# Score banks handed out one at a time in a causal attention stage

## The edit

Each slot gets a first bank (`bank_at`) from a running count over four banks: slots of group 0, whose tiles have at most 512 columns, take one bank, all others two. For each slot the program works out which earlier slot last held one of its banks (`freed_by`), and TensorE waits for that slot to be scaled, in place of slot `s - 2`. VectorE reads just as many banks as the slot fills. The order of the instructions on each engine is not touched.

```diff
--- before.py
+++ after.py
@@ -568,6 +568,7 @@
 SM_SCALE = 1.0 / HD ** 0.5
 NU = B * H
 NTB = 3
+SBANKS = 4
 NPAIR = 6
 HALF = P // 2
 NTOP = 32
@@ -648,6 +649,14 @@
             second = SECOND_WORK + (k0 + kn) // 2 if ends_tile(s) else 0
             pace.append(pace[-1] + SLOT_WORK + kn + second)
 
+        bank_at, freed_by, held_by, bank = {}, {}, {}, 0
+        for s, (n, k0, kn) in enumerate(slots):
+            width = 1 if tiles[n][1] == 0 else SBANKS // 2
+            bank_at[s] = bank
+            freed_by[s] = max(held_by.get(i, -1) for i in range(bank, bank + width))
+            held_by.update({i: s for i in range(bank, bank + width)})
+            bank = (bank + width) % SBANKS
+
         def row_free(s):
             n, k0, kn = slots[s]
             u, q, r = tiles[n]
@@ -866,7 +875,7 @@
                 at_k0 = (QUAD * q + r) * P + P - 1 - k0
                 f = factor[u % 2]
                 f = f[:, at_k0::-1] if at_k0 == kn - 1 else f[:, at_k0:at_k0 - kn:-1]
-                nc.vector.tensor_tensor_reduce(out=rows[q][:, r, k0:k0 + kn], in0=ps[:, 2 * (s % 2):2 * (s % 2) + 2, :].rearrange("p a b -> p (a b)")[:, 0:kn],
+                nc.vector.tensor_tensor_reduce(out=rows[q][:, r, k0:k0 + kn], in0=ps[:, bank_at[s]:bank_at[s] + -(-kn // G), :].rearrange("p a b -> p (a b)")[:, 0:kn],
                                                in1=f, scale=1.0, scalar=top[:, (s - 1) % NTOP:(s - 1) % NTOP + 1] if k0 else 0.0,
                                                op0=ALU.mult, op1=ALU.max, accum_out=top[:, s % NTOP:s % NTOP + 1]).then_inc(scaled, 1)
 
@@ -923,13 +932,13 @@
                 u, q, r = tiles[n]
                 if s == first_slot[u]:
                     pe.wait_ge(qk_in[u % 2], 16 * LOADS * (u // 2 + 1))
-                if s >= 2:
-                    pe.wait_ge(scaled, s - 1)
+                if freed_by[s] >= 0:
+                    pe.wait_ge(scaled, freed_by[s] + 1)
                 for i, k in enumerate(range(k0, k0 + kn, G)):
                     wd = min(G, k0 + kn - k)
                     for a in range(0, P, QW):
                         at = (QUAD * q + r) * P + a
-                        last = mm(ps[a:a + QW, 2 * (s % 2) + i, 0:wd], qx[u % 2][:, at:at + QW], kx[u % 2][:, k:k + wd], start=True, stop=True)
+                        last = mm(ps[a:a + QW, bank_at[s] + i, 0:wd], qx[u % 2][:, at:at + QW], kx[u % 2][:, k:k + wd], start=True, stop=True)
                 last.then_inc(s_psum, 1)
 
             def wait_for_rows(c):
```

## The computation

```python
# x: (4, 2048, 256), 16 heads of 16; xn = layernorm(x)
R = abs(pos[:, None] - pos[None, :])
R_hat = (1.0 + exp(v)) / (1.0 + exp(v - w * R))          # per head
scores = relu(einsum('bhqd,bhkd->bhqk', q, k)) * R_hat
scores = where(causal, -inf, scores)
attn = softmax(scores / sqrt(16), axis=-1)
ctx = einsum('bhqk,bhkd->bhqd', attn, v)
x = x + ctx @ Wo + bo + ffn(xn)
```

## Baseline

| | |
|---|---|
| time, median of 3 runs | 3824.33 us (3824.33 to 3826.51) |
| the profiled execution's own time | 3819.74 us |
| its span | 3817.9 us |
| PE busy | 3611.7 us (95%) |
| DVE busy | 2769.0 us (73%) |
| ACT busy | 1655.8 us (43%) |
| POOL busy | 846.5 us (22%) |
| mean granted TensorE clock | 0.991 |

### Profiler output for the unedited kernel

One profiled execution on the slowest core, in us unless ns is written; L12 is line 12 of the kernel. 1 busy time (PEld: TensorE's weight loads), 2 busy tenths in 40 slices (PEclk: granted clock), 3 DMA queues, 4 the chain that ended last, 5 costly groups with the idle time before them and its releaser, 6 DMA issues. The chain is left out here.

```text
span 3817.9 us, 122938 instructions
## 1 busy us (share of the span) xinstructions
PE 3611.7 (95%) x51200; PEld 2270.9 (59%) x51200; DVE 2769.0 (73%) x5593; ACT 1655.8 (43%) x3138; POOL 846.5 (22%) x1486
## 2 busy tenths in 40 slices
PE   7999999999999999989999999999999999999998
PEld 4555555555555555556666666666666666666666
DVE  4444444444444443279999999999999999999996
ACT  3222222222222222136666655665565555655655
POOL 1333333333333333311111111111111111111110
PEclk9999999999999999989999999999999999999999
DMA  3111100111011000232222222223222223222221
GB/s 104 34 33 33 33 32 29 33 33 33 27 33 33 27 25 28 64 94 66 68 67 69 69 69 80 77 77 91 65 80 75 78 74 90 62 79 80 80 77 39
DMA packets 111304, 223.33 MB, mean 58 GB/s; under 512 B 8160, under 2 KB 85472, under 8 KB 102624
## 3 DMA queue, kind: packets, MB, share of 16 engines
q1 hardware_dynamic: 110816, 216.19, 19.3%
HBM read 165.70 MB, written 50.47 MB: 57 GB/s over the span
## 5 line engine op out<-in xcount | busy, mean ns | idle before, releaser
L807 ACT ACTIVATE probs<-ps_attn 128x512 f32<-128x512 f32 x2176 | 1182.1, 595 | 808.1 <-PE ps_attn L955 806.0
L973 PE MATMUL ps_attn<-probs,vx 128*32 128x128 f32 x17408 | 831.6, 277 | 15.3 <-issue 11.1
L955 PE MATMUL ps_attn<-ident,rows 64*128 64x64 f32 x17408 | 785.5, 230 | 29.0 <-issue 14.7
L878 DVE TENSOR_SCALAR rows<-rows,row_max 128x1664 f32<-128x1664 f32 (+15 forms) x1024 | 801.3, 783 | 0.0
L955 PEld LDWEIGHTS ps_attn<-ident,rows 64*128 64x128 f32 x17408 | 639.9, 139 | 257.0 <-issue 138.9
L800 POOL TENSOR_SCALAR_AFFINE_SELECT rows<-rows 128x128 f32<-128x128 f32 x1024 | 302.2, 295 | 1809.3 <-DVE rows L878 1809.3
L441 DVE TENSOR_TENSOR act<-ps,silu_w 128x512 f32<-128x512 f32 x256 | 175.2, 689 | 641.2 <-POOL silu_w L238 641.2
L973 PEld LDWEIGHTS ps_attn<-probs,vx 128*32 128x32 f32 x17408 | 460.1, 110 | 226.2 <-issue 21.6
L238 POOL TENSOR_TENSOR silu_w<-silu,weightT 128x512 f32<-128x512 f32 x256 | 339.2, 1325 | 1066.1 <-ACT silu L312 1065.3
L869 DVE CUSTOM_DVE_ANT_0 rows<-ps_attn,early 128x640 f32<-128x640 f32 (+7 forms) x512 | 452.0, 883 | 29.4 <-PE ps_attn L932 29.1
L869 DVE CUSTOM_DVE_ANT_0 rows<-ps_attn,factor 128x640 f32<-128x640 f32 (+7 forms) x512 | 452.2, 883 | 16.7 <-PE ps_attn L932 16.4
(11 more groups left out here) (105 smaller groups left out, 2952.6 us busy)
## 6 DMA issues: line engine op xcount, KB each, us to landing
early<-table SPq DMA_DIRECT2D x32, 1024.0 KB, 19.3
factor<-table SPq DMA_DIRECT2D x32, 1024.0 KB, 19.1
q_parts<-early SPq DMA_DIRECT2D x96, 128.0 KB
k_parts<-early SPq DMA_DIRECT2D x96, 128.0 KB
early<-q_parts SPq DMA_DIRECT2D x32, 384.0 KB
early<-k_parts SPq DMA_DIRECT2D x64, 192.0 KB
qx<-q_parts SPq DMA_DIRECT2D x32, 384.0 KB
kx<-k_parts SPq DMA_DIRECT2D x64, 192.0 KB
```

The costliest lines, as they stand in the source:

```text
L807: nc.scalar.activation(dst, src, func, scale=scale).then_inc(t_read, 1)
L878: nc.vector.tensor_scalar(row, row, 0.0, top[:, s % NTOP:s % NTOP + 1], ALU.max, ALU.subtract).then_inc(row_done, 1)
L955: last[h] = nc.tensor.transpose(bank_of("half", (j, h))[:, at:at + HALF], rows[q][own, r, k * P:(k + 1) * P], ident[own, own])
L973: last = mm(ps[a * QW:(a + 1) * QW, ACC, q * P:(q + 1) * P].rearrange("p (h c) -> p h c", h=2), vx[u % 2][:, k, :], probs_of(c, a), start= ...
```

## Measured

About level: a run takes 0.3% less time than it did.

With the change the kernel takes 3812.9 us (median of 7 runs, 3809.47 to 3817.9) against 3824.33 us before (median of 7, 3819.54 to 3827.92): a ratio of 0.997, 95% interval 0.9959 to 0.9981, so about 11.4 us less.

What follows compares the result with a forecast made beforehand. VectorE was taken to bound the attention stage, so only its idle time could go: half of 6.5 us ahead of the 128x640 form, 3824.3 - 3.3 = 3821 us, range 3805 to 3830.

Steps and rivals of the forecast that it cites:

- the case given the most weight: Whole kernel: time stays within 0.2% of the kernel before; chance 0.60.
- faster, 0.29: Whole kernel: time falls by more than 0.2%; chance 0.29, against 0.11 for slower.
- VectorE sets the pace in the attention stage: Attention stage: VectorE is busy 293.50 of 300 us, TensorE 275.90; only VectorE's idle time can be taken away.
- TensorE's wait moves two slots back and its length is not gained: Behind the short group: TensorE arrives about 1.3 us sooner at tile 8's second slot and waits about 1.3 us longer.
- everything behind stays at its time: Slots after tile 8's second slot: they keep their times, since that slot still waits for the fourth tile.
- The gain is half of the 6.5 us of idle time ahead of the 128x640 form: Slot right behind the short group: half of VectorE's 3.7 + 2.8 = 6.5 us idle is saved, 3.3 us.
- the waits of 0.60 and 1.25 us: TensorE's waits for VectorE ahead of the short group's second and fourth tiles; 118 us over 64 units if all alike.
- The waits ahead of the 128x768 form stay: Behind the slot where order is restored: VectorE's largest idle share, 12.8 us for one such form, is out of reach.
- The way to a gain of 24 us: The 1.3 us earlier start carries through to the 128x768 waits, giving about 3800 us; no separate chance given.
- The way to the other side: Short group: TensorE writing the neighbouring bank slows 256 VectorE reads by some 0.05 us each, giving 3837 us; slower 0.11.

## Review

### Why the prediction came out as it did

The main cause: TensorE no longer waits ahead of the fourth tile (tile 3) of the short group, the four tiles whose scores fit one bank each. With that one wait put back and everything else as changed, the kernel took 3823.3 us, a ratio of 0.9992 (0.998 to 1.0004) to the kernel before; with that one wait in its new form and all others as before it took 3812.3 us, a ratio of 0.9961 (0.9948 to 0.9974). The wait for tiles 1 and 2, the wait of tile 8, the tile behind the group, and the place of the banks are not needed for the gain; what they might add by themselves lies within the first interval, 0.2% at most.

The prediction forecast 3821 us, within 3805 to 3830, and 3812.9 us was measured. The width of the range holds that, not the sum: the gain is 11.4 us where 3.3 us was added up, and the case given the most weight, a time within 0.2% (0.60), is not the one that the median of 0.3% shows (faster, 0.29). Step by step:

- **VectorE sets the pace in the attention stage.** Right: in a 300 us stretch of that stage it is busy 293.50 us before and 293.60 us after.
- **TensorE's wait moves two slots back and its length is not gained.** Right in the main. In one unit 1.25 us ahead of tile 3 became 1.14 us ahead of the second slot of tile 8. What TensorE waited for VectorE ahead of scores (weight loads and matmuls each counted; us, times) is nearly as long in all, before and then after:

```profile
  DVE row_max L869: 327.4, 586
```

```profile
  DVE row_max L878: 316.0, 602
```

  That everything behind stays at its time missed in a small but decisive way: two things happen between the old place of the wait and the new one.
- **The gain is half of the 6.5 us of idle time ahead of the 128x640 form (tile 8's first slot is one of it), 3.3 us.** This is the term that was mis-sized. That idle time fell by 5.7 us, to 0.8 us. The larger error was to take VectorE's idle column as the measure of what it loses to late scores.
 - First, an instruction whose operands are there in time starts before its predecessor ends. Before, tile 8's first slot started 0.16 us after its scores in 63 of 64 units, so it was the scores that set its start, in the median 0.014 us before the predecessor's end; after, the scores came 1.14 us ahead, and it started 0.085 us before. That is 0.07 us a unit, 64 x 0.07 = 4.5 us as an estimate, and the page shows it as no idle time at all.
 - Second, in four units of the profiled execution before, 3.4 us of the lower clock began where TensorE's wait ahead of tile 3 ends. All idle time ahead of the first slot of tile 8, 4.5 us, lay in these four and in one where the clock fell a tile earlier; all ahead of that of tile 9, 1.9 us, lay in the four. After the change no unit had the fall there, and 0.8 us (the unit with the earlier fall) and 0.0 us were left.
 - Together these account for most of the step from tile 3 to tile 9: VectorE's time there is 11.3 us less over all units. The wait ahead of tile 11's first slot gave about 2 us back, and VectorE's stretch as a whole is 10.2 us shorter.
- **The forecast did not ask what TensorE's waits do to its clock.** It had the waits of 0.60 and 1.25 us in its rows and counted them only as time that TensorE can spare. The mean granted clock was 0.992 to 0.994 in the 13 runs of the two kernels without the wait ahead of tile 3, and 0.987 to 0.992 in 27 runs of the two kernels with it. How the 11.4 us divide between the earlier start and the clock differs from run to run, since the stretches do; in the two profiled executions it is, by the figures above, about half each.
- **The waits ahead of the 128x768 form stay.** Right: 12.8 + 8.7 = 21.5 us became 13.7 + 9.5 = 23.2 us, all of it ahead of tile 11's first slot. Of the 21.5 us, the units of odd number (`factor`), before:

```profile
L869 DVE CUSTOM_DVE_ANT_0 rows<-ps_attn,factor 128x768 f32<-128x768 f32 x96 | 91.6, 954 | 8.7 <-PE ps_attn L932 8.7
```

  The way to a gain of 24 us, by which the earlier start would carry through to them, did not open. That the second slot of tile 8 restores the old order there fits its 1.14 us of waiting, but no run takes that wait away.
- **The way to the other side, slower reads of a short tile while TensorE writes the neighbouring bank.** It did not happen; the 0.05 us a read that was put on it came from no row. The groups of tiles 1 and 0 in even units before, and then after (busy, mean ns of one, idle before), with a mean that moves by 1 ns:

```profile
L869 DVE CUSTOM_DVE_ANT_0 rows<-ps_attn,early 128x256 f32<-128x256 f32 x32 | 13.3, 417 | 1.1 <-PE ps_attn L932 1.0
...
L869 DVE CUSTOM_DVE_ANT_0 rows<-ps_attn,early 128x128 f32<-128x128 f32 x32 | 9.1, 286 | 1.8 <-PE ps_attn L932 1.8
```

```profile
L878 DVE CUSTOM_DVE_ANT_0 rows<-ps_attn,early 128x256 f32<-128x256 f32 x32 | 13.4, 418 | 0.3 <-PE ps_attn L941 0.2
L878 DVE CUSTOM_DVE_ANT_0 rows<-ps_attn,early 128x128 f32<-128x128 f32 x32 | 9.2, 287 | 2.0 <-PE ps_attn L941 2.0
```

That the lower clock follows from the waits is shown by comparison of kernels (4 and 7 such stretches at this place in the profiled executions of the two kernels with tile 3's wait, 0 and 1 in those of the two without), not by an experiment that holds the lead of tile 8's scores and changes the clock alone; this was not tried. The recorded times hint at the same split. On one chip, runs whose mean granted clock was recorded as 0.992 took 3819.23 and 3819.92 us with the kernel before and 3814.59 and 3814.79 us with only tile 3's wait in its new form: about 5 us between them at the same clock. They are too few, and the clock is recorded too coarsely, to show it.

### What to carry to other kernels

Where one engine is nearly full, look not only at its idle column but at whether each instruction starts before the one in front of it has ended; a slot that recurs in every unit and starts just at that end can cost without showing idle time. A short lead of its inputs alone does not tell: tile 10's first slot has a median lead of 0.16 us before the change too, and starts 0.084 us before its predecessor's end. A wait that is taken from an engine with time to spare may only move, as here, but what lies between its old and its new place can gain. And when TensorE's waits bunch, read its granted clock just behind them before calling them free.

### What the runs showed of the hardware

- A VectorE instruction whose inputs were written well ahead starts about 0.085 us before its predecessor's end in the profile; tile 8's first slot, which before the change started 0.16 us after its scores in 63 of 64 units, began 0.014 us before it in the median. The Trainium skill, page "Perfetto Trace Analysis", section "DVE / Act Engine Instruction (TENSOR_ADD, Activation, etc)", says that the next instruction may begin to fetch once the one in front has finished executing, while the profiler's end is the acknowledgement of its last write; the trace agrees, with 0.08 us of overlap in the unit shown.
- Waits of TensorE for VectorE of 1.25 us and less, close together, were followed in four of 64 units by a stretch at 1.2 GHz: in one of them busy 2.37 of 4.00 us, then a granted clock of 0.50. In the same unit with the longer of them moved, busy 3.56 of 4.00 us, the clock stayed at 1.00. The Trainium skill, page "TensorE: Matmul & The Clock Gate", section "A second HAM failure mode: psum-queue depth-cycling", tells of a kernel that cycles through banks and whose frequent short idle times between groups of matmuls make the clock go back and forth; this case agrees, with 9 stretches before and 5 after.
